# Third stage of a two-layer FFT convolution: inverse units placed between mix units of the next tile

## What was changed

`phases()` yields single units. Of the next tile, mix units 0 to 4 come first; then inverse unit u of this tile stands behind mix unit 4 + 2u, so the sixth stands behind mix unit 14. Mix unit 15 and the second half follow. In the first three tiles all inverse units use banks 0 to 3; only in the last tile do they alternate between the two sets. Inverse unit u waits for ScalarE to have emptied the set of u - 1. TensorE's wait for all six outputs ahead of a second half is gone (ScalarE's own order still keeps it from copying into that half too early). SyncE's order for tile t becomes: quarter 2 of tile t + 1, the stores of the six inverse units of tile t, then quarter 3 of tile t + 1 and quarters 0 and 1 of tile t + 2. Before, it was the six stores and then quarters 0 to 3 of one tile. All work, the tiles and the sizes of DMAs stay.

```diff
--- before.py
+++ after.py
@@ -657,6 +657,7 @@
         TURN_AFTER = [3, 7, 11, 14, GROUPS_K - 1]
         TURN_FROM = {g: last + 1 for g, last in zip(TURN_AFTER, [-1, *TURN_AFTER])}
         MIXES = OWN * UNITS
+        MIX_FIRST = 4
 
         def layer_operands(g):
 
@@ -665,14 +666,23 @@
 
         def phases():
 
-            yield "mix", 0, 0
-            yield "mix", 0, 1
-            for t in range(OWN):
-                if t + 1 < OWN:
-                    yield "mix", t + 1, 0
-                yield "invert", t, 0
-                if t + 1 < OWN:
-                    yield "mix", t + 1, 1
+            for c in range(2):
+                for i in range(HALF_UNITS):
+                    yield "mix", 0, HALF_UNITS * c + i
+            for t in range(OWN - 1):
+                for i in range(HALF_UNITS):
+                    yield "mix", t + 1, i
+                    u, odd = divmod(i - MIX_FIRST, 2)
+                    if not odd and 0 <= u < WIDES:
+                        yield "invert", t, u
+                for i in range(HALF_UNITS):
+                    yield "mix", t + 1, HALF_UNITS + i
+            for u in range(WIDES):
+                yield "invert", OWN - 1, u
+
+        def wide_set(t, u):
+
+            return u % 2 if t == OWN - 1 else 0
 
         def half_of(t, c):
             return mixed[:, (2 * t + c) % HALVES]
@@ -693,19 +703,24 @@
                 for c in range(LOADS // 2, LOADS):
                     load(sp, 0, c)
 
-                for kind, t, h in phases():
-                    if kind == "mix" and t + 1 < OWN and (h or t == 0):
-
-                        for c in range(LOADS // 2 * h if t == 0 else 0, LOADS // 2 * (h + 1)):
-                            sp.wait_ge(mix_ready, UNITS * t + UNITS // LOADS * (c + 1))
-                            load(sp, t + 1, c)
-                    if kind == "invert":
-                        for u in range(WIDES):
-                            m = t * WIDES + u
-                            sp.wait_ge(o_done, 2 * m + 2)
-                            for j in range(2):
-                                sp.dma_start(out[t, 2 * u + j],
-                                             oring[m % ORING][:, CPAIRS * j:CPAIRS * (j + 1), :]).then_inc(o_out[m % ORING], 16)
+                def next_load(t, c):
+
+                    if t < OWN:
+                        sp.wait_ge(mix_ready, UNITS * (t - 1) + UNITS // LOADS * (c + 1))
+                        load(sp, t, c)
+                next_load(1, 0)
+                next_load(1, 1)
+                for t in range(OWN):
+                    next_load(t + 1, 2)
+                    for u in range(WIDES):
+                        m = t * WIDES + u
+                        sp.wait_ge(o_done, 2 * m + 2)
+                        for j in range(2):
+                            sp.dma_start(out[t, 2 * u + j],
+                                         oring[m % ORING][:, CPAIRS * j:CPAIRS * (j + 1), :]).then_inc(o_out[m % ORING], 16)
+                    next_load(t + 1, 3)
+                    next_load(t + 2, 0)
+                    next_load(t + 2, 1)
                 for s in range(ORING):
                     sp.wait_ge(o_out[s], 32 * len(range(s, OWN * WIDES, ORING)))
 
@@ -752,12 +767,11 @@
                                              scale=WSCALE[:, r:r + 1])
                     ins.then_inc(w_high, 1)
 
-                def leave(t, c):
-                    half = half_of(t, c)
-                    for i in range(HALF_UNITS):
-                        n = UNITS * t + HALF_UNITS * c + i
-                        act.wait_ge(mix_ready, n + 1)
-                        act.copy(half[:, UNIT * i:UNIT * (i + 1), :].rearrange("p s c -> p (s c)"), psM[n % 4]).then_inc(mix_left, 1)
+                def leave(t, v):
+                    n = UNITS * t + v
+                    c, i = divmod(v, HALF_UNITS)
+                    act.wait_ge(mix_ready, n + 1)
+                    act.copy(half_of(t, c)[:, UNIT * i:UNIT * (i + 1), :].rearrange("p s c -> p (s c)"), psM[n % 4]).then_inc(mix_left, 1)
 
                 def finish(t, u):
                     m = t * WIDES + u
@@ -765,17 +779,16 @@
                         act.wait_ge(o_out[m % ORING], 32 * (m // ORING))
                     for h in range(2):
                         act.wait_ge(inv_ready, 4 * m + 2 * h + 2)
-                        first = 4 * (m % 2) + 2 * h
+                        first = 4 * wide_set(t, u) + 2 * h
                         src = ps[:, first:first + 2, :].rearrange("p r (n q) -> p q r n", q=WIDE)
                         dst = oring[m % ORING][:, :, HALF * h:HALF * h + HALF].rearrange("p q (r n) -> p q r n", r=2)
                         act.activation(dst, src, ACT.Copy, scale=FIN[:, t:t + 1]).then_inc(o_done, 1)
 
-                for kind, t, h in phases():
+                for kind, t, i in phases():
                     if kind == "mix":
-                        leave(t, h)
+                        leave(t, i)
                     else:
-                        for u in range(WIDES):
-                            finish(t, u)
+                        finish(t, i)
 
             @block.tensor
             def _(pe):
@@ -847,57 +860,52 @@
                         pe.matmul(v[:, :, half_b_cols], M1[half, 1:2], even_odd(ident_sb[half, CA:CH]), start=False,
                                   stop=True).then_inc(bias_ready, 1)
 
-                def mix(t, c):
-                    for i in range(HALF_UNITS):
-                        v = HALF_UNITS * c + i
-                        n = UNITS * t + v
-                        if v % (UNITS // LOADS) == 0:
-                            pe.wait_ge(hl_in[v // (UNITS // LOADS)], 16 * (t + 1))
-                        if n >= 4:
-                            pe.wait_ge(mix_left, n - 3)
-                        if t and c and i == 0:
-
-                            pe.wait_ge(o_done, 2 * WIDES * t)
-                        for j in range(UNIT):
-                            s = UNIT * v + j
-                            k = FREQ_OF[s]
-                            dst = psM[n % 4][:, CH * j:CH * j + CH]
-                            if s == 0:
-                                row = slice(BLOCK * t, BLOCK * t + 1)
-                                pe.matmul(dst, ones[row, :], bias_row[row, :], start=True, stop=False, tile_position=(BLOCK * t, 0))
-                            for w, x in enumerate((0, 0, 1, 1, 2)):
-                                mm = pe.matmul(dst, hl[:, s, x, :], W[:, k, w, :], start=(w == 0 and s > 0), stop=(w == WTILES - 1))
-                        mm.then_inc(mix_ready, 1)
-
-                def invert(t):
+                def mix(t, v):
+                    n = UNITS * t + v
+                    if v % (UNITS // LOADS) == 0:
+                        pe.wait_ge(hl_in[v // (UNITS // LOADS)], 16 * (t + 1))
+                    if n >= 4:
+                        pe.wait_ge(mix_left, n - 3)
+                    for j in range(UNIT):
+                        s = UNIT * v + j
+                        k = FREQ_OF[s]
+                        dst = psM[n % 4][:, CH * j:CH * j + CH]
+                        if s == 0:
+                            row = slice(BLOCK * t, BLOCK * t + 1)
+                            pe.matmul(dst, ones[row, :], bias_row[row, :], start=True, stop=False, tile_position=(BLOCK * t, 0))
+                        for w, x in enumerate((0, 0, 1, 1, 2)):
+                            mm = pe.matmul(dst, hl[:, s, x, :], W[:, k, w, :], start=(w == 0 and s > 0), stop=(w == WTILES - 1))
+                    mm.then_inc(mix_ready, 1)
+
+                def invert(t, u):
                     two = [half_of(t, c) for c in range(2)]
-                    for u in range(WIDES):
-                        m = t * WIDES + u
-                        if u % 2 == 0:
-                            pe.wait_ge(turned, BLOCKS * (2 * t + 1) + u + 2)
-                        if u == 1:
-
-                            pe.wait_ge(mix_left, min(UNITS * (t + 1) + HALF_UNITS, MIXES))
-                        for c in range(2):
-                            for a in range(2):
-                                for r in range(ROWS):
-                                    if m >= 2 and c == 0 and a == 0:
-                                        pe.wait_ge(o_done, 2 * (m - 2) + r // 2 + 1)
-                                    rows = slice(BLOCK * r, BLOCK * r + BLOCK)
-                                    cols = slice(CH // 2 * a + WIDE * u, CH // 2 * a + WIDE * (u + 1))
-                                    mm = pe.matmul(psO[m % 2][r][HALF * a:HALF * a + HALF, :], inv_sb[rows, c, :],
-                                                   two[c][rows, :, cols], start=(c == 0), stop=(c == 1),
-                                                   tile_position=(BLOCK * r, HALF * a))
-                                    if c == 1 and a == 1:
-                                        mm.then_inc(inv_ready, 1)
```

(31 more changed lines are left out.)

## The computation

```python
def conv(x, w_proj, fft_filter):          # P = 8, DIM = 192
    y = einsum('oc,bchw->bohw', w_proj, x)
    yp = patches of y, 8 x 8
    f = rfft2(yp) * fft_filter            # one filter for each channel and frequency
    return irfft2(f), put back as (b, c, h, w)

x = x + conv(gn(x), w0, filter0)          # gn: 32 groups, eps 1e-5, no affine part
x = x + conv(gn(x), w1, filter1)          # x: (4, 192, 256, 256) float32
```

## The kernel as it stood

| what | before |
|---|---|
| time, median of 3 runs (lowest to highest) | 735.05 us (733.56 to 738.01) |
| the profiled execution: its time, span of its slowest core (5) | 727.9 us, 726.0 us |
| spans of the 8 cores | 710.2 to 726.0 us |
| busy on core 5: TensorE, VectorE, ScalarE | 589.2, 466.3, 364.4 us |
| 580 to 600 us (mix alone): TensorE busy, DMA rate | 20.00 us, 218 GB/s |
| 620 to 640 us (last inverse units, then mix): TensorE busy, DMA rate | 13.49 us, 221 GB/s |
| TensorE before mix units (L869), idle until ScalarE's L771 from 520 us on | 21.3 us, 3 times |

### Its profile

One profiled execution on the slowest core, in us unless ns is written; L12 is line 12 of the kernel. 1 busy time (PEld: TensorE's weight loads), 2 busy tenths in 40 slices (PEclk: granted clock), 3 DMA queues, 4 the chain that ended last, 5 costly groups with the idle time before them and its releaser, 6 DMA issues.

```text
span 726.0 us, 15189 instructions; the slowest of 8 cores (710.2 to 726.0 us)
## 1 busy us (share of the span) xinstructions
PE 589.2 (81%) x6261; PEld 527.9 (73%) x6261; DVE 466.3 (64%) x968; ACT 364.4 (50%) x674; POOL 121.6 (17%) x101
## 2 busy tenths in 40 slices
PE   3299699997999979999916785688999598699673
PEld 2299699997999979999915664566995394593640
DVE  0377578984788768788958858955199158058060
ACT  5683583946567473946008201224456456355434
POOL 0330604223060602415640002000000000000000
PEclk9599989998999999999955788779999899799888
DMA  8589981899549991798970244000998799899317
GB/s 260 209 264 295 256 288 59 277 276 265 172 149 289 255 331 31 258 253 184 237 176 1 81 116 131 0 1 15 202 205 231 237 220 268 246 208 280 156 56 293
DMA packets 192424, 140.29 MB, mean 193 GB/s; under 512 B 167444, under 2 KB 173028, under 8 KB 191972
## 3 DMA queue, kind: packets, MB, share of 16 engines
q1 hardware_dynamic: 191266, 137.67, 71.6%
q10 hardware_dynamic: 1090, 1.65, 0.8%
HBM read 63.78 MB, written 50.36 MB: 157 GB/s over the span
## 4 chain that ended last, share of the span: by engine, by line
PE 51%; DMA 25%; DVE 11%; ACT 6%; SPq 4%; issue 3%; ACTq 1%; DVEq 0%
PE ps L869 16%; PE ps L429 15%; DMA big<-x_gram 10%; DMA kept<-high_low 5%; DMA big<-by_frequency 3%; PE ps L475 3%; PE ps L477 3%; DMA out<-big 3%; DVE big L923 3%; PE ps L832 3%; DMA out<-wts 3%; SPq L291 2%; ACT wts L771 2%; PE ps L888 2%; PE ps L837 1%
## 5 line engine op out<-in xcount | busy, mean ns | idle before, releaser
L429 PE MATMUL ps<-region,big 128*128 128x128 f32 x1392 | 167.2, 284 | 18.5 <-DVE high_low L564 13.7
L429 PEld LDWEIGHTS ps<-region,big 128*128 128x128 f32 x1392 | 164.9, 200 | 19.8 <-issue 19.4
L1077 DVE STREAM_TRANSPOSE big<-big 128x1024 f32<-128x1024 f32 x48 | 102.7, 2252 | 95.9 <-ACT big L760 95.9
L869 PE MATMUL ps<-region,high_low 128*128 128x192 f16 x1280 | 114.8, 256 | 21.3 <-ACT wts L771 21.3
L869 PEld LDWEIGHTS ps<-region,high_low 128*128 128x128 f16 x1280 | 112.1, 102 | 26.0 <-issue 24.8
L346 ACT ACTIVATE region<-big 128x1024 f16<-128x1024 f32 x96 | 100.5, 1047 | 25.6 <-DMA big<-x_gram 25.2
L476 PE MATMUL ps<-region,high_low 128*128 128x64 f16 x512 | 98.6, 193 | 0.0
L602 DVE SCALAR_TENSOR_TENSOR region<-ps,tscale,region 128x512 f32<-128x512 f32 x119 | 87.0, 747 | 16.5 <-PE ps L483 15.9
L760 ACT COPY big<-ps 128x384 f32<-128x384 f32 x128 | 61.3, 479 | 59.9 <-PE ps L869 59.9
L888 PE MATMUL ps<-big,inv_sb 32*64 32x512 f32 x768 | 58.0, 645 | 11.4 <-DVE big L1077 6.0
L369 ACT ACTIVATE big<-ps 128x504 f16<-128x504 f32 x88 | 50.0, 588 | 26.6 <-PE ps L429 25.5
(11 more groups left out here) (188 smaller groups left out, 871.2 us busy)
## 6 DMA issues: line engine op xcount, KB each, us to landing
big<-x_gram SPq DMA_DIRECT2D x96, 512.0 KB, 6.2
kept<-high_low SPq DMA_DIRECT2D x8, 3072.0 KB, 20.7
out<-big SPq DMA_DIRECT2D x24, 512.0 KB, 3.6
out<-wts SPq DMA_DIRECT2D x24, 512.0 KB, 4.1
big<-by_frequency SPq DMA_DIRECT2D x1, 3840.0 KB, 18.4
big<-filter_rows SPq DMA_DIRECT2D x3, 768.0 KB, 5.1
big<-by_frequency SPq DMA_DIRECT2D x2, 960.0 KB, 23.4
big<-filter_rows SPq DMA_DIRECT2D x1, 1536.0 KB, 7.7
```

The lines of the kernel that those rows point to most:

```text
L429: mm = pe.matmul(psD[b % 4][:, P * q:P * (q + 1)], xring[:, i % XRING, 4 * (b % 2) + q, :], fwd_sb[:] if b < unscaled(t) else fwd_scale[:, ...
L869: mm = pe.matmul(dst, hl[:, s, x, :], W[:, k, w, :], start=(w == 0 and s > 0), stop=(w == WTILES - 1))
L1077: dve.transpose(v, v).then_inc(turned, 1)
```

## Measured

The kernel now needs 1.0% more time.

The change made the kernel slower by 1%: a median of 742.22 us against 734.79 us on the same chips, ratio 1.0101 (95% interval 1.0084 to 1.0119). A second set of runs of the same kernel on another chip gave 736.17 against 729.3 us, ratio 1.0096 (1.0063 to 1.0129). Medians are over all executions, while ratios leave out those in which the cores of one die ran some per cent longer at a lower granted clock, so a ratio is not always the quotient of its two medians.

What follows compares the result with a forecast made beforehand. The prediction took SyncE's queue of loads and stores to bound the third stage. Gains of 6 us (first tile) and 4 us (middle tiles), less 2.5 us at the end, made about 8 us less: 727 us, range 717 to 737.

Steps and rivals of the forecast that it cites:

- SyncE's queue sets the pace, not TensorE: Third stage: loads (some 31 us) and stores (20 us) fill a tile's 51.6 us; filling TensorE's idle time alone gains nothing.
- Stores would then hold about 18 us instead of 20: Store phases of the two middle tiles: minus 2 us for each, minus 4 us together.
- The pace of one bank set: Third stage's inverse units: unit u + 1 waits for ScalarE's scaling of u, estimated at 3.7 us a unit.
- The two full store buffers: Start of a store phase: two outputs are ready during the loads, so one scaling, 2.12 us, less.
- The first tile's inverse starts earlier: First tile: its inverse starts near 543 instead of 551.03 us, with the queue free; some 6 us stay.
- The end: Last tile: quarter 3 lands 10.8 us after the last store, TensorE waits, the last mix ends 2 to 3 us later.
- The sum: Whole kernel: 6 us from the first tile plus 4 from middle tiles minus 2.5 at the end, about 8 less.
- The way to the other side: Quarter 3 late in every tile, TensorE waits 6 us; three tiles lose 3 us each, 744 us; over 1% slower: 0.07.

## Review

### Why the prediction was wrong

The prediction was 727 us, 8 less than before; measured was 742.22 us against 734.79, 7.4 more. The main cause is the one bank set that the inverse units of the first three tiles now share. It binds TensorE and ScalarE into a loop of 2.15 + 2.12 = 4.27 us a unit, and each phase of six stores takes 22 us instead of 19. Put alone into the kernel before, with no mix unit between inverse units, it made the time 737.68 us against 728.13, and its three store phases 9.1 us longer. The changed kernel itself was not run with two sets, since there the mix units take the other four banks.

The sizes below are means of the 8 cores in one execution of each kernel; for the change it is a second one, on a chip about as fast as that of the profile before. "Into the stage" counts from the third stage's first mix matmul.

- **SyncE's queue sets the pace, not TensorE: right for the loads, not for the stores.** After the change the loads still hold the queue without a gap, the first store follows them within 0.05 us, and the loads between the store phases take 32 to 34 us, where they took 33 before, though TensorE waited 26 us for loads. The same queue order in the kernel before, where more work stands behind the late quarter, did lengthen that stretch, from 33 to 41 us. In a store phase, though, the queue mostly waits: a pair of stores occupies it for 0.8 to 1.4 us, six pairs for 5 to 7 of the 19 us. What paces it there is how soon an output is ready, and that is where the change was felt. The Trainium skill's "DMA: Bandwidth & Descriptors", section Latency and other measured facts, gives 261 GB/s for a transposing DMA with a non-contiguous middle dimension. The loads here are slower: a quarter of 1.57 MB (128 x 16 x 384 x 2 bytes) held the queue 15.49 / 2 = 7.7 us, 203 GB/s.
- **"Stores would then hold about 18 us instead of 20": this step failed, and it decided the sign.** It had three terms. The pace of one bank set was estimated at 3.7 us a unit, from no row; it is 4.27. The two halves of the loop could have been read before: the first inverse unit took 2.02 us in the chain until ScalarE could start, and the two scalings 2.12 us, 4.14 us already. The two full store buffers were to save one scaling, 2.12 us. They are real (two stores issued 1.9 us apart at 607.61 and 609.52, and 1.1 us apart at 664.40 and 665.48), but the third output then has to wait until the first store has landed (5.66 us), and TensorE, which had waited behind it, was granted 0.50 of its clock from 671 to 677 us. The third store comes 7.9 us after the first, where two turns of the loop are 8.54, and the fourth 4.7 to 4.8 us behind it; at most a microsecond is saved. And "20" was one phase of the slowest core; the mean of the 24 phases is 18.9 us. Instead of 4 us less, the two middle tiles brought 6.0 us more in their store phases, and the first tile, for whose stores the sum had no term, 3.9 us more: 9.9 in all.
- **The first tile's inverse starts earlier: right.** 6 us were forecast to stay; the first store comes 8.5 us earlier (39.28 against 47.77 us into the stage). The longer store phase behind it takes 3.9 us of that back, so the queue is done with this tile's stores 4.6 us earlier.
- **The end: the mechanism right, the size not.** 2 to 3 us were forecast for the last quarter behind the last store; it cost 5.9 us (30.93 against 25.07 us). In the first profile of the change the load landed after 12.60 us and not 10.8, and TensorE, idle until then, was granted 0.50 and then 0.67 of its clock, so that eight mix units took 8.75 us. At the full clock 16 units took 13.31 us in the kernel before, so eight take 13.31 / 2 = 6.7 us. The kernel before paid for this clock too: its 16 units after the last interleaved store took 15.77 us and not 13.31, the first of them at the granted clock of 0.50 (us, busy us and count of the engines, granted clock, DMA share, GB/s):

```profile
679.00:682.00 3.00, 3.00 (x21) 2.77 (x19) 0.00 (x0) 0.96 (x2) 0.00 (x0) 0.50 0.81 324
```

The forecast set this 15.77 us, with the low clock in it, against a load and mix units at the full clock: the clock stood on one side of the comparison only.

- **The sum.** Forecast: -6 - 4 + 2.5. Measured in the stage: -8.5, +9.9, -1.1 in the loads between, +5.9, and -0.1 for the rest, 6.1 us; the time moved by 7.
- **The way to the other side**, which gave 744 us, named a late quarter 3 in every tile as its cause: TensorE waits for it, and ScalarE, blocked on a store, holds up the mix copies. The time was near it, but not for that reason. TensorE did wait for loads in the middle tiles, yet the stretches of loads did not grow. ScalarE's block on a store is real, 5.71 us in the third tile, and it held TensorE for 3.85 us. SyncE's old order in the changed kernel brought back only 0.4% (ratio 1.006 instead of 1.0096, with overlapping intervals), and part of that is its own trade: 8.4 us less at the end, 3.0 more up to the first store, 1.4 more in the loads.

What stays open: with half the scaling work in both kernels, the changed one is still 0.5% slower; how much of that is TensorE's interleaved pace of 3.66 us, how much the wait for the first store to land, and how much the end was not taken apart. Nor was it measured what the changed kernel would take with the inverse units on two sets.

### What to carry to other kernels

Where one unit's buffer goes from two sets to one, add up the loop before anything else: the producer's time to its first result plus the consumer's time to the last release is the new period, even if both engines are mostly idle. Two output buffers that are full at the start help the first two stores only; the third waits for the first to land. Filling an idle engine is worth only what it moves on the path that sets the pace, here the start of the first store. A load that is put behind the last store of a stage is paid with its whole latency. And compare like with like: a stretch read from the trace can hold a low clock that an estimate from unbroken work leaves out.

### What the runs showed that was not expected

- The 32-row inverse matmuls can be mixed with full-size ones almost for free: 32 of them take 1.90 us between mix units, and a pair of mix units 1.76 us instead of 1.66.
- A ScalarE pass over PSUM does not halve with its columns: 0.68 us for 128x512 against 1.11 us for 128x1024, both float32, so about 0.25 us of each does not depend on the size, if the rest goes with the columns (an estimate from these two).
- The new order of the queue alone, with the same bytes and the same work, cost the kernel before 3.1%.
